# First attention of a fused transformer kernel: ScalarE's copy out of the shared PSUM bank is put ahead of each tile's exponentials

**Profile.** How to read it: one execution, slowest core, us unless ns; L and a number is a source line. 1 busy time by engine, 2 the same in 40 slices (tenths; PEclk the granted TensorE clock), 3 DMA queues, 4 the chain that set the end, 5 groups by cost and what they waited for, 6 DMA issues and landing times. The chain is left out here.

```text
span 3286.6 us, 47668 instructions
## 1 busy us (share of the span) xinstructions
PE 2849.6 (87%) x15116; PEld 1773.0 (54%) x15117; DVE 1661.9 (51%) x5085; ACT 1335.7 (41%) x3478; POOL 385.9 (12%) x405
## 2 busy tenths in 40 slices
PE   9799888988986999977888638798999996999978
PEld 6355554555543666744556415565677773444434
DVE  6556566556653222227777675444111114667763
ACT  2244444444441333326767412222222224656654
POOL 3200110011001000022210001132000003212002
PEclk9899999999987999988999859899999997989989
DMA  9690000000005211110000000611111101000001
GB/s 160 212 336 1 9 9 2 8 9 9 5 5 189 87 32 34 34 58 22 18 10 1 4 16 0 222 34 41 41 32 32 32 29 48 18 9 18 1 12 34
DMA packets 117742, 153.85 MB, mean 47 GB/s; under 512 B 12630, under 2 KB 102442, under 8 KB 117066
## 3 DMA queue, kind: packets, MB, share of 16 engines
q1 hardware_dynamic: 80137, 104.19, 10.6%
q10 hardware_dynamic: 28224, 25.70, 2.5%
q0 software_dynamic: 9216, 21.84, 2.2%
HBM read 80.43 MB, written 71.26 MB: 46 GB/s over the span
## 5 line engine op out<-in xcount | busy, mean ns | idle before, releaser
L806 ACT ACTIVATE a_s<-a_s,a_neg_max 128x333 f32<-128x333 f32 x384 | 216.7, 565 | 382.8 <-DVE a_neg_max L846 382.8
L2832 ACT ACTIVATE a_e<-psum_banks 128x999 f32<-128x999 f32 x256 | 252.2, 1003 | 125.6 <-PE psum_banks L2762 122.9
L1997 PE MATMUL psum_banks<-f_w_up,f2b_x_t 128*128 x784 | 242.5, 463 | 0.7 <-ACT f2b_x_t L2017 0.6
L846 DVE CUSTOM_DVE_ANT_0 a_s<-psum_banks,a_bias 128x333 f32<-128x333 f32 x384 | 178.2, 502 | 81.5 <-PE psum_banks L719 73.0
L1252 ACT ACTIVATE a_s<-a_s,a_neg_max 128x205 f32<-128x205 f32 (+2 forms) x384 | 193.0, 508 | 23.7 <-DVE a_neg_max L1291 23.7
L2876 DVE TENSOR_REDUCE a_den<-a_e 128x4 f32<-128x1332 f32 x96 | 147.0, 1536 | 93.4 <-ACT a_e L2832 93.3
L2041 ACT ACTIVATE f0b_hid_t<-psum_banks,f0b_b_up 128x128 f32<-128x128 f32 x392 | 106.4, 382 | 208.1 <-PE psum_banks L1985 208.1
L1997 PEld LDWEIGHTS psum_banks<-f_w_up,f2b_x_t 128*128 128x128 f32 x784 | 146.6, 192 | 74.8 <-issue 3.1
L2010 PE MATMUL psum_banks<-f_w_down,f0b_hid_t 128*128 x784 | 179.3, 382 | 3.2 <-ACT f0b_hid_t L2041 2.7
L1997 PE MATMUL psum_banks<-f_w_up,f0b_x_t 128*128 x392 | 178.4, 599 | 0.6 <-ACT f0b_x_t L2017 0.6
L730 PE MATMUL psum_banks<-ident,a_s 128*128 128x128 f32 (+1 forms) x1152 | 162.9, 279 | 15.7 <-ACT a_p_t L798 14.1
(11 more groups left out here) (390 smaller groups left out, 5187.3 us busy)
## 6 DMA issues: line engine op xcount, KB each, us to landing
x_rows_dram<-h_stream SPq DMA_DIRECT2D x1, 21504.0 KB, 65.4
y_rows_dram<-h_stream SPq DMA_DIRECT2D x1, 21504.0 KB, 128.0
f_w_up<-f_wgu_dram SPq DMA_DIRECT2D x8, 1408.0 KB, 13.0
f_w_up<-f_w_dram SPq DMA_DIRECT2D x8, 1024.0 KB, 9.5
f_w_down<-f_w_dram SPq DMA_DIRECT2D x8, 1024.0 KB, 11.6
f0b_x<-x_rows_dram ACTq DMA_DIRECT2D x49, 128.0 KB, 2.1
y_rows_dram<-f0b_y ACTq DMA_DIRECT2D x49, 128.0 KB, 1.7
f2b_x<-x_rows_dram ACTq DMA_DIRECT2D x49, 128.0 KB, 2.1
```

Source lines behind the costliest of these rows:

```text
L806: last = nc.scalar.activation(part, part, ACT.Exp, bias=neg_max[:, g % 2, t, x:x + 1], scale=-1.0, accum_out=row_sum[:, g % 2, t, x:x + 1])
L846: last = nc.vector.tensor_tensor_reduce(out=s[:, g % 2, x, t, :], in0=psum[:, S_BANK + 2 * (f % 2) + x, 0:SEQ], in1=w.bias[:, 2 * c + x, o ...
L1997: last = nc.tensor.matmul(psum[:, u, 0:HALF], x_t[:, k, :], plan.w_up[:, bass.ds(e, 1), k, u * HALF:(u + 1) * HALF].rearrange("p a f -> p ...
L2832: nc.scalar.activation(e[:, g % 2, first:first + BANKS, :], psum[:, b:b + BANKS, 0:SEQ], ACT.Exp, scale=SCALE).then_inc(scores_drained, 1)
```

**Starting point.**

| | before |
|---|---|
| time, median of 3 | 3278.9 us |
| the profiled execution's own time | 3289.52 us |
| its span | 3286.6 us |
| TensorE busy | 2849.6 us (87%) |
| VectorE busy | 1661.9 us (51%) |
| ScalarE busy | 1335.7 us (41%) |
| exponentials of the first attention (L806), first and last start | 128.6 and 987.8 us |
| these exponentials, 384 of them, median | 566 ns |

**Task.**

```python
def _L0_attn_ref(x, Wq, Wkv, Wo, bo, rel_emb):
    # per sample, on the normalised stream; 16 heads of 64
    q, k, v = split_heads(x @ Wq), split_heads(x @ Wkv[:, :INNER]), split_heads(x @ Wkv[:, INNER:])
    scores = q @ k.T * DIM_HEAD ** -0.5 + bias(rel_emb)
    probs = softmax(scores)
    return merge_heads(probs @ v) @ Wo + bo      # added to the stream
```

**Change tried.** In each tile, ScalarE empties the first shared item before it applies the tile's exponentials and the router's exponential; until now it did so after them. Items that VectorE empties are skipped by this helper on ScalarE. The orders of TensorE and VectorE stay as they are.

```diff
                 for g in range(STEPS):
                     for t, items in enumerate(thirds(g)):
+                        for item in items[:1]:
+                            drain_beside(item)
                         if g < LAST:
                             exponentials(g, t)
                         n, c = divmod(g, PAIRS)
                         if 1 <= n < NS and (c, t) == (6, 0):
                             router.act_exp(act, n - 1)
-                        for item in items[:1]:
-                            drain_beside(item)
                         if 1 <= g <= LAST:
                             for j in (2 * t, 2 * t + 1):
                                 drain_transposed((g - 1, j // NT, j % NT))
```

**Predicted.** TensorE, busy 89.24 of 100 us, was taken to set the pace in the first attention. Of 52.2 us of waits for the q copy, 15 would be given back: 3278.9 - 37 = 3242 us, range 3220 to 3272.

**After the run.** Change in run time: -1.1%.

| | before | after |
|---|---|---|
| time, median of 4 runs | 3279.86 us | 3242.68 us (3234.53 to 3246.19) |
| ratio, 95% interval | | 0.9887 (0.9864 to 0.9910) |
| the profiled execution's own time, span | 3289.52, 3286.6 us | 3244.52, 3242.6 us |
| exponentials of the first attention, first to last start | 128.6 to 987.8 us | 129.2 to 946.9 us |

The kernel is 37.2 us faster, 1.1%. In the profile the first attention (first to last exponential) shrank from 859.2 to 817.7 us, by 41.5 us. The stage behind it starts earlier by about as much: the first transposes of the expert blocks (L1985) start at 1007.3 us and not at 1048.1 us. So the difference arose where the change acts. The profiled execution before, at 3289.52 us, lies 9.7 us above its median, so this pair of profiles shows some 4 us more than the medians do.

A forecast was written before the change was run, and what follows sets the result against it.

The forecast's parts named there:

- The wait for the q copy goes almost whole: First attention: TensorE's shared-bank fills after q wait 52.2 us for ScalarE's q copy; nearly all of it should go.
- Late bias makes the long waits: First attention: where VectorE is late with the bias, exponentials and q copy are late too; those waits reach 2 us.
- 15 us given back, because the delayed exponentials reach TensorE in VectorE's heavy steps: Exponentials start about 0.65 us later; in norms and router TensorE waits for VectorE, returning a quarter to a third.
- The other side, the loop of bias, exponentials and divide takes over and adds 65 us: About 100 of 192 tiles delayed 0.65 us each: 65 added against 52 saved, near 3292 us; slower by over 0.2%: 0.11.
- A lower clock for a busier TensorE: TensorE, first attention: would also push towards slower, but at 89% busy it runs at 1.00; no size or own chance.

**Why the prediction was right, and where a step was not.**

**The main cause, shown.** One shared PSUM bank takes all of TensorE's fills other than scores, transposed probabilities and the mix with v, and TensorE could not fill it again until ScalarE had copied q out; ScalarE did so behind two exponentials that themselves waited for VectorE's bias. TensorE waited 55.3 us for that copy before and 0.5 us after, and the kernel went from 3279.86 to 3242.68 us. With the q copies alone put ahead the kernel took 3238.34 us, ratio 0.9884 (0.9859 to 0.9910): all of the gain. With only the v, input and routed copies put ahead it took 3284.52 us, ratio 1.0015 (1.0002 to 1.0027): none of it.

The order on ScalarE is what decides, since a copy that is ready does not overtake an exponential that is not. The Trainium skill, "PSUM — Partial Sum Buffer", section "Engine vs sequencer instructions", calls the queues of ScalarE, VectorE and GpSimdE "strict FIFO"; the trace before agrees: at 659.22 us a q fill was through (657.83 + 1.39), ScalarE was idle until 660.27, and the copy came only at 661.40.

```profile
657.83 1.39 PE L691 MATMUL psum_banks<-a_x_t,a_w_q 128*128 128x333 f32 x4
...
658.34 1.05 DVE L169 TENSOR_SCALAR a_xn<-h_stream,a_moments,a_rstd 128x256 f32<-128x256 f32 x3
...
659.30 0.50 DVE L846 CUSTOM_DVE_ANT_0 a_s<-psum_banks,a_bias 128x333 f32<-128x333 f32 x1
...
660.27 0.57 ACT L806 ACTIVATE a_s<-a_s,a_neg_max 128x333 f32<-128x333 f32 x1 [2.86 <-DVE a_neg_max L846]
660.84 0.56 ACT L806 ACTIVATE a_s<-a_s,a_neg_max 128x333 f32<-128x333 f32 x1
661.40 0.42 ACT L791 ACTIVATE a_q_t<-psum_banks 128x333 f32<-128x333 f32 x1
...
661.87 2.43 PE L696 MATMUL psum_banks<-a_w_v,a_x_t 128*128 128x512 f32 x4 [2.00 <-ACT a_q_t L791]
```

These lines are of the kernel before, all engines (start, duration in us). Of the 2.18 us from fill to copy, 1.05 us are VectorE, late with the bias after a normalisation (L169), and 1.13 us the two exponentials.

**The wait for the q copy goes almost whole: right.** 52.2 us were forecast for 160 to 1060 us; the trace gave 54.8 us from 120 us on.

**Late bias makes the long waits: right in direction.** With the copy put between the two exponentials, still behind the bias, the kernel took 3271.71 us: 7.5 us of the 37 us, and the waits for q were still 42.5 us, of which the exponential still ahead can make up at most 38 x 0.57 = 22 us.

**15 us given back, because the delayed exponentials reach TensorE in VectorE's heavy steps: this is the step that failed, though the sum held.** The forecast had half of what came back: in the trace it is 30.4 us of waits. The sum also lacked two terms that it had put at nothing. The waits of other fills fell too, that of the second input transpose by 7.3 us and small ones by about 1 us, and so did TensorE's own busy time, by 8.3 us. In the profiles the sum is 54.8 + 7.3 + 1.1 + 8.3 - 30.4 = 41.1 us, where 52.2 - 15 = 37 us had been said: 15 us more came back, and 19 us more were saved. The difference to the 37.2 us of the medians is that of the profiled execution before, which was slower than its median. That 37 was met is luck.

The place was right for less than half of what came back. Where VectorE takes the statistics of a norm just before a tile, it gives that tile's bias late, the exponentials are late, and the copy of the routed tile stands behind them. The fill of k behind that copy waits 1.61 us in each of five samples; in the sixth, where no norm comes before the tile, it waits 0.51 us. These are lines of the kernel after:

```profile
397.81 1.07 DVE L148 BATCH_NORM_STATS2 a_stats<-h_stream 128x6 f32<-128x256 f32 x3
...
399.46 0.50 DVE L846 CUSTOM_DVE_ANT_0 a_s<-psum_banks,a_bias 128x333 f32<-128x333 f32 x1
...
400.43 0.57 ACT L806 ACTIVATE a_s<-a_s,a_neg_max 128x333 f32<-128x333 f32 x1 [0.99 <-DVE a_neg_max L846]
...
401.88 0.47 ACT L791 ACTIVATE a_x_t<-psum_banks 128x384 f32<-128x384 f32 x1
...
402.41 1.39 PE L691 MATMUL psum_banks<-a_x_t,a_w_k 128*128 128x333 f32 x4 [1.61 <-ACT a_x_t L791]
```

That row grew by 7.4 us. The wait of q behind the router's counts, another heavy step of VectorE, grew by 5.2 us, from 1.0 to 6.2. Together 12.6 of the 30.4 us came where the forecast had looked for them.

The reason given, the delay that the moved copies put on the exponentials, was not confirmed. With one more copy behind each of the 55 q copies, 26 us of ScalarE in all, the kernel took 3241.72 us; the wait at the transposes was 27.1 us against 26.1, that behind the routed tile 9.3 against 9.0, and that behind the counts 6.2 in both. ScalarE had room for them, since it still waited 188.6 us for the bias. A cost of a few us is not excluded: the first attention of its profile was 4.6 us longer, and its executions had a higher granted clock (0.9445 on average, 0.9420 with the change alone).

The largest part that came back is in a light step. The wait at the transposes rose from 14.1 to 26.1 us, and it rose above all in the step with the fewest shared items, one q and one k: in five samples this step now holds 10.6 us of it (0.70 and 1.39 to 1.55 us each time), where it held 1.3 us before (0.23 to 0.38 us each time). Here it is, in the kernel after, all engines (start, duration in us):

```profile
346.77 0.49 DVE L846 CUSTOM_DVE_ANT_0 a_s<-psum_banks,a_bias 128x333 f32<-128x333 f32 x1
...
347.73 0.57 ACT L806 ACTIVATE a_s<-a_s,a_neg_max 128x333 f32<-128x333 f32 x1 [1.64 <-DVE a_neg_max L846]
348.30 0.56 ACT L806 ACTIVATE a_s<-a_s,a_neg_max 128x333 f32<-128x333 f32 x1
348.86 0.75 ACT L798 ACTIVATE a_p_t<-psum_banks 77x333 f32<-77x333 f32 x2
...
349.19 0.69 DVE L837 TENSOR_SCALAR a_s<-a_s,a_inv_sum 128x333 f32<-128x333 f32 x2
349.34 1.54 PE L730 MATMUL psum_banks<-ident,a_s 128*128 128x128 f32 x6 [1.55 <-ACT a_p_t L798]
349.80 0.50 DVE L846 CUSTOM_DVE_ANT_0 a_s<-psum_banks,a_bias 128x333 f32<-128x333 f32 x1
```

From bias to bias the tile takes 3.03 us (346.77 to 349.80): bias, two exponentials, divide, one behind the other. TensorE has too little work there to fill it, and waits 1.55 us for a transposed tile's bank whose copy stands behind the same exponentials. Before, the same tile took 3.02 us (362.08 to 365.10); TensorE came to it later, held up by the q copy (1.34 us at 361.46), and waited 0.38 us at 364.64. The wait has moved downstream; in this tile it was not made by the change.

**The other side, the loop of bias, exponentials and divide takes over and adds 65 us: it did not happen.** VectorE did wait longer for exponentials (133.7 us, 99.6 before), but 43.5 us less for scores (29.5, 73.0 before). In single tiles, as the one above, this loop does set the pace, before and after. With the v, input and routed copies alone ahead the kernel was 5 us slower; whether the loop or a lower clock made that is open.

**A lower clock for a busier TensorE: it did not come.** The forecast took the clock of one stretch, 1.00, for the whole. In the trace the clock fell to the lower of its two levels (1.2 GHz) for 41 us of the first attention before and for 28 us after, and TensorE's busy time fell by 8.3 us, from 767.25 to 758.98, for the same 3853 matmuls. Before, it fell at 663.3 us, after the 2.00 us wait for the q copy that ended at 661.87. Whether fewer waits keep the clock up is not shown by one profile of each. The clock is not the gain: over whole executions it averaged 0.9413 before (19 of them) and 0.9420 after (4). Over those 19 the time fell by 2.6 us for each 0.001 of clock, so this is worth about 2 us of the 37, an estimate.

**What to carry to other kernels.**

Where one bank serves many fills and an engine works through its list in order, put the copy that frees the bank ahead of work that waits for a third engine; what can be won is read before the change is made, from the bottleneck engine's wait for that very copy (here 55 us; the kernel gained 37). Count on part of it coming back as waits at the next places where the chains meet, here 30 us: where the bottleneck engine has least to do, and where the third engine is late. Move only what another engine waits for: the 55 q copies alone brought everything, the other 46 alone nothing.

**What the runs showed of the hardware.**

ScalarE's copy of one shape (128x333) took a median of 473 ns out of SBUF, in the run with the added copies. The q copy out of PSUM took a median of 427 ns before, right behind the exponentials, and 450 ns after, where ScalarE had waited for it. The Trainium skill, "ScalarE: Activation LUTs", section "What ACT_TABLE_LOAD costs", has 186 ns and 0.833 ns per element for an activation with immediate scale and bias, so 463 ns by estimate; the traces agree within 10%. For one with its bias from a tile, as the exponential, it has 280 ns and 0.833 ns per element, 557 ns by estimate; the trace after has a median of 562 ns.

TensorE's granted clock in the first attention was not steady: it was at its lower level for 41 us before, 28 us after, and 65 us with the v, input and routed copies alone ahead, where TensorE's busy time for the same 3853 matmuls was 767.25, 758.98 and 777.93 us.
